# Reordering the pipelined attention steps: logits between two window sums, expert picks over two steps, row scatters one step sooner

## The diff under test

- TensorE: the turn of x2 comes first in a step, then the window sum of the first row, the logits, the window sum of the second row, the count of pairs, the turn of x, the output product and the projections.
- VectorE: `pick` 0 to 6 run at lag 9, `pick` 7 to 11 and all of `place` at lag 10; the first `multiply` comes ahead of `stats2`.
- ScalarE: the copies of x2T and the logits come right behind `norm3` and ahead of `shift_x` and the exponential; the copies of xT and of the queries come behind that of attT.
- GpSimd: `scatter` has lag 10 instead of 11, and the low parts of `w2` are gone from its list; VectorE makes all eight of them, seven behind its steps and one in the expert stage.

```diff
             run_steps(pool, NU, [(6, weigh_exp), (8, rstd3), (6, values), (7, rstd2),
-                                 (11, scatter), (14, low)], 4)
+                                 (10, scatter)], 4, NU)
...
             run_steps(v, NU, [
-                (8, stats2), (6, multiply(0)), (8, moments2), (8, split_bias), (6, multiply(1)),
-                (6, reduce_heads(0)), (11, pick(11)), (10, pick(0)), (6, reduce_heads(1)), (10, pick(1)),
-                (6, largest_score), (11, place(0)), (10, pick(2)), (6, lower), (11, place(1)),
-                (10, pick(3)), (8, residual), (11, place(2)), (10, pick(4)), (8, stats3),
-                (11, place(3)), (10, pick(5)), (8, moments3), (10, pick(6)), (6, sums),
-                (10, pick(7)), (6, denominator), (10, pick(8)), (6, invert), (10, pick(9)),
-                (10, pick(10)), (6, attention_weights), (6, values)], 4)
+                (6, multiply(0)), (8, stats2), (6, multiply(1)), (8, moments2), (8, split_bias),
+                (6, reduce_heads(0)), (10, pick(7)), (10, pick(8)), (6, reduce_heads(1)),
+                (10, pick(9)), (10, pick(10)), (6, largest_score), (10, pick(11)), (6, lower),
+                (9, pick(0)), (8, residual), (9, pick(1)), (10, place(0)), (8, stats3), (9, pick(2)),
+                (10, place(1)), (8, moments3), (9, pick(3)), (10, place(2)), (6, sums), (9, pick(4)),
+                (10, place(3)), (6, denominator), (9, pick(5)), (6, invert), (9, pick(6)),
+                (6, attention_weights), (6, values)], 4)
...
-            for u in (NU - 7, NU - 5, NU - 3):
+            for u in range(1, NU - 1, 2):
                 low_of(v, nc.vector, u)
...
             run_steps(act, NU, [(1, evac_xT_ahead), (0, norm1_ahead), (2, evac_qkv), (9, norm3),
-                                (1, evac_xT_then), (8, shift_x), (6, expo), (5, copy_q),
-                                (7, evac_attT), (9, evac_x2T), (9, evac_logits),
-                                (13, w2_high), (0, norm1_then),
-                                (0, connect)])
+                                (9, evac_x2T), (9, evac_logits), (8, shift_x), (6, expo),
+                                (7, evac_attT), (1, evac_xT_then), (5, copy_q), (13, w2_high),
+                                (0, norm1_then), (0, connect)])
...
-            def window_sum(u, k):
-
-                need(pe, s_aT, u)
-                for c in range(C):
+            def window_sum(c):
+                def stage(u, k):
+                    if c == 0:
+                        need(pe, s_aT, u)
                     pe.wait_ge(s_wvp, C * u + c + 1)
                     pe.wait_ge(s_wvd, C * u + c + 1)
...
-            run_steps(pe, NU, [(1, turn_x), (2, qkv_ahead), (7, window_sum), (9, turn_x2),
-                               (7, out_product), (9, logits), (1, qkv_then), (2, connect),
-                               (10, count_pairs)], 2, NU)
+            run_steps(pe, NU, [(2, qkv_ahead), (9, turn_x2), (7, window_sum(0)), (9, logits), (7, window_sum(1)),
+                               (10, count_pairs), (1, turn_x), (7, out_product),
+                               (1, qkv_then), (2, connect)], 2, NU)
```

More of the change, by code:

```diff
@@ L863, in scatter @@
                     send(u - 1, (k // 2 + 1) % 2, 1)
-            def low(u, k):
-                if k % 2 == 1 and not (isinstance(u, int) and u >= NU - 7):
-                    low_of(pool, nc.gpsimd, u)
             pool.wait_ge(s_cn, 15)
             run_steps(pool, NU, [(6, weigh_exp), (8, rstd3), (6, values), (7, rstd2),
-                                 (11, scatter), (14, low)], 4)
+                                 (10, scatter)], 4, NU)
             send(NU - 1, (NU // 2 + 1) % 2, 1)
@@ L1443, in turn_x @@
                 need(pe, s_xT, w)
-                need(pe, s_lgs, w - APART)
+                need(pe, s_lgs, w - APART + 1)
                 for c in range(C):
@@ L1488, in window_sum @@
                     mm.then_inc(s_ws, 1)
+                return stage
             def out_product(u, k):
@@ L1503, in turn_x2 @@
                 need(pe, s_lgs, u)
-                pe.wait_ge(s_xT, min(u + APART + 1, NU) if isinstance(u, int) else u + APART + 1)
+                pe.wait_ge(s_xT, min(u + APART, NU))
                 for c in range(C):
```

## The computation

```python
x = x + layernorm(attn(layernorm(x)))
x = x + layernorm(ffn(layernorm(x)))

# attn, per head (16 heads of 16)
scores = einsum('bhld,bhlwd->bhlw', Q, Kw) / sqrt(DH)
fw = softmax(scores) * conn
fw = fw / (fw.sum(-1, keepdims=True) + 1e-9)
out = einsum('bhlw,bhlwd->bhld', fw, Vw) @ wo.T + bo

# ffn
raw_gate = softmax(x @ gate)
topk_scores, topk_idx = top_k(raw_gate, 2)
gate_topk = mask * raw_gate / sum
h = relu(x @ W1[e] + b1[e])
out = sum over the picked e of gate_topk * (h @ W2[e] + b2[e])
```

## Baseline

| what | value |
|---|---|
| median of 3 runs | 668.41 us (667.26 to 669.96) |
| profiled execution: time, span | 668.25 us, 666.4 us |
| TensorE busy over the span | 533.9 us (80%) |
| VectorE busy | 484.4 us (73%) |
| ScalarE busy | 329.8 us (49%) |
| GpSimd busy | 337.4 us (51%) |
| 120 to 140 us: TensorE, VectorE, GpSimd busy, granted clock | 19.76, 19.13, 11.77 us, 1.00 |
| 160 to 180 us: the same | 18.86, 19.01, 15.15 us, 1.00 |
| 240 to 260 us: the same | 17.60, 18.14, 15.43 us, 0.82 |
| 260 to 280 us: the same | 10.83, 19.33, 15.00 us, 0.60 |
| 340 to 360 us: the same | 0.00, 9.71, 12.58 us, 0.50 |

### Profiler output for the unedited kernel

One profiled execution on the slowest core, in us unless ns is written; L12 is line 12 of the kernel. 1 busy time (PEld: TensorE's weight loads), 2 busy tenths in 40 slices (PEclk: granted clock), 3 DMA queues, 4 the chain that ended last, 5 costly groups with the idle time before them and its releaser, 6 DMA issues.

```text
span 666.4 us, 13643 instructions
## 1 busy us (share of the span) xinstructions
PE 533.9 (80%) x3870; PEld 495.6 (74%) x3871; DVE 484.4 (73%) x1106; ACT 329.8 (49%) x637; POOL 337.4 (51%) x374
## 2 busy tenths in 40 slices
PE   6996999999999947678502999999999999998000
PEld 2875888888898846678402999999999999998000
DVE  7559789988899988986463676666666666664493
ACT  1562344444444413131313776776767767663393
POOL 2203455557868777887772034334343433434294
PEclk9897999999999969596655999999999999999555
DMA  9336111111112121211175132222222222211793
GB/s 318 51 65 163 32 33 32 32 33 65 65 65 65 64 66 65 64 65 61 53 189 145 35 96 85 75 95 66 92 87 71 95 71 87 87 56 57 295 356 130
DMA packets 38816, 62.04 MB, mean 93 GB/s; under 512 B 9397, under 2 KB 27728, under 8 KB 38256
## 3 DMA queue, kind: packets, MB, share of 16 engines
q1 hardware_dynamic: 30144, 41.21, 20.9%
q0 software_dynamic: 6816, 18.69, 7.8%
q10 hardware_dynamic: 1808, 1.58, 1.0%
HBM read 33.10 MB, written 26.83 MB: 90 GB/s over the span
## 4 chain that ended last, share of the span: by engine, by line
PE 61%; POOL 11%; issue 11%; DVE 7%; DMA 3%; ACT 3%; DVEq 1%; SPq 0%; POOLq 0%; ACTq 0%
PE psC L1484 10%; PE psC L690 6%; PE psC L691 6%; PE psC L695 6%; PE psA L1456 5%; POOL rows_in L853 4%; PE psB L1497 3%; PE psA L671 3%; PE psA L672 3%; PE psA L673 3%; PE psB L672 3%; PE psB L673 3%; PE psB L671 3%; PE psT L640 3%; PE psC L1456 2%
## 5 line engine op out<-in xcount | busy, mean ns | idle before, releaser
L598 POOL DMA_INDIRECT rows_back<-ysb,xid x78 | 92.2, 1182 | 170.5 <-DVE xid L546 153.7
L1484 PE MATMUL psC<-con,wval 128*128 128x128 f32 x896 | 109.8, 286 | 0.1
L1484 PEld LDWEIGHTS psC<-con,wval 128*128 128x128 f32 x896 | 108.2, 202 | 0.4
L715 POOL TENSOR_TENSOR wval<-fw,V 128x1536 f32<-128x1536 f32 x32 | 89.2, 2807 | 18.4 <-DVE fw L1048 15.0
L690 PE MATMUL psC<-w2l,hTh 128*128 x312 | 84.0, 302 | 0.0
L691 PE MATMUL psC<-w2h,hTh 128*128 x312 | 77.4, 282 | 0.0
L853 POOL DMA_INDIRECT rows_in<-Q,slots x64 | 64.4, 1006 | 22.8 <-issue 22.5
L527 DVE TENSOR_TENSOR w1l<-w1r,w1h 128x1024 fp32r<-128x1024 f32 x39 | 47.8, 1225 | 30.1 <-issue 29.4
L992 DVE TENSOR_TENSOR prod<-psB,K 128x1792 f32<-128x1792 f32 x32 | 63.9, 2002 | 1.1 <-ACT psB L1350 0.9
L1004 DVE TENSOR_REDUCE raw<-prod 128x112 f32<-128x1792 f32 x32 | 63.8, 2008 | 0.0
L690 PEld LDWEIGHTS psC<-w2l,hTh 128*128 128x128 f32 x312 | 59.6, 191 | 0.0
(11 more groups left out here) (218 smaller groups left out, 1317.2 us busy)
## 6 DMA issues: line engine op xcount, KB each, us to landing
xg<-rows_in SPq DMA_DIRECT2D x39, 258.0 KB, 2.8
yp<-rows_back SPq DMA_DIRECT2D x16, 512.0 KB, 4.6
xs<-in_x SPq DMA_DIRECT2D x4, 1024.0 KB, 11.0
w1r<-in_w SPq DMA_DIRECT2D x8, 512.0 KB
w2r<-in_w SPq DMA_DIRECT2D x8, 512.0 KB, 3.8
out_x<-fin SPq DMA_DIRECT2D x8, 512.0 KB, 2.7
rows_in<-fill SPq DMA_DIRECT2D x11, 258.0 KB, 5.8
rows_back<-ysb,xid POOLq DMA_INDIRECT x78, 2.4
```

Source lines behind the costliest of these rows:

```text
L598: nc.gpsimd.indirect_dma_start(rows_back, bass.IndirectOffsetOnAxis(ap=xid[:, k, b:b + 1], axis=0), ysb[:, k, b, :], None).then_inc(s_yst[ ...
L715: return on.tensor_tensor(wval[:, c, lo * D:hi * D].rearrange("p (a d) -> p a d", d=DH), fw[:, c, lo * H:hi * H].rearrange("p (a o) -> p a ...
L1484: mm = nc.tensor.matmul(psW[:, (i * C + c) * P:(i * C + c + 1) * P], wval[:, c, w * D + i * P:w * D + (i + 1) * P], ident, start=(w == 0), ...
```

## Forecast, written ahead of the run

TensorE was taken to bound the steps until about 222 us, then the loop from VectorE's scores through count, window sum and output product to the statistics. +13 - 9 - 4.5, about zero, gave 669 us, range 660 to 679.

## Timing with the edit

Slower: a run takes 2.1% more time than it did.

The changed kernel takes 682.93 us in the median (679.82 to 683.17, 4 runs) against 668.09 us for the kernel before: 1.0207 times its time, 95% interval 1.0171 to 1.0244. It is slower by 2.1%, some 15 us; the interval lies wholly above 1, so the loss is clear of the noise, but it reaches to both sides of 2%. The profiled execution has a span of 681.3 us, against 666.4 us. (One correction to the description of the kernel before: GpSimd made four of the eight low parts of `w2` there and VectorE four, so four moved, as the prediction says.)

A forecast was written before the change was run, and what follows sets the result against it.

The forecast's parts named there:

- the steps with projections: Attention steps until about 222 us: TensorE waits 1.75 us for ScalarE's norm, 17.5 against 16.4 us; +13 us with the ninth start.
- the late steps: Five attention steps after the last projections: fall from 17.4 to 15.6 us, what VectorE and GpSimd need; about -9 us.
- the end of attention: GpSimd's scatters behind attention: one group of four less, -5.4 us, of which the logits take back 1 us.
- The main cause: Turn of x2 heads TensorE's step and waits for ScalarE's norm behind the copy of V: some 1.75 us idle per step.
- a ninth start: Beyond the eight steps with projections: some 3 us more, as shift of x and exponential stand behind the logits' copy.
- the way to slower: Late steps stay at 17.4 us, as GpSimd's own chain is as long as VectorE's: about 678 us; chance of slower 0.34.
- the four low parts of w2 moved to VectorE cost nothing: Behind attention, where VectorE is half idle: four more w2 low parts there were to cost nothing.

## Looking back

### Why the prediction was wrong

The prediction was 669 us, 660 to 679, as the sum of about +13 us in the steps with projections, -9 us in the late steps and -4.5 us at the end of attention. Measured were 682.93 us, 2.1% slower than before.

**The main cause was named, and slightly undersized.** TensorE makes sixteen window sums, one for each unit, and a step is the time from the start of one to the next. In the changed kernel TensorE's step begins with the turn of x2, which needs a norm that ScalarE's list puts behind the copy of V, and so behind the last projection of the step before. TensorE idles some 1.7 us at each of these boundaries, 13.3 us in eight of them. Forecast were steps of 17.5 us against 16.4 us; they took 17.64 us, against 16.18 us before, since only three of the eight were of the slow kind. That is +11.7 us over eight steps where +9 to +10 us were forecast. The further 3 us, forecast for a ninth start because the shift of x and the exponential now run late on ScalarE, came out as 1.9 us and from another cause, a ninth wait for the norm in front of the third window sum. One entry moved in ScalarE's list, so that the norm runs ahead of the copies, brought the steps to 15.75 us and the kernel from 682.9 to 666.2 us. This wait alone is worth 16.7 us, more than the whole slowdown of 15 us; without it the changed kernel is 0.4% faster than the one before. Moving the shift of x ahead on ScalarE, with the norm left late, kept the step at 17.64 us, so the late shift is no part of it.

**The start was missing from the sum.** The prediction treated the move of the turn of x behind the projections as neutral. For the first six units it is not: nothing stands between the turn and the next projection that would hide the turn's copy, so TensorE waits 1.94, 1.82 and 1.26 us in front of three projections, and the first window sum starts at 67.96 instead of 63.43 us. That sum also ran 8.15 instead of 6.42 us long, with a granted clock of 0.91 from 60 to 80 us against 1.00 before, and the step from it took 16.15 instead of 14.86 us, another 1.3 us; the first wait for the norm, with 1.9 us, makes up the rest of the +7.7 us at the third window sum. With the turn put back to the head of the step for those units the kernel took 677.8 us, 5.1 us less.

**The late steps were mis-sized, and this is the largest term that failed.** These are the five steps after the last projections. Forecast were -9 us: five steps of 17.4 us were to fall to 15.6 us, what VectorE and GpSimd were estimated to need. But 17.4 us was the mean of two steps; all five took 84.1 us before, 16.8 us each. And they fell only to 81.4 us, 16.3 us each: -2.7 us. The prediction took the count of pairs to be out of the loop once it stood behind the window sums, and VectorE and GpSimd to work side by side. Instead they go on waiting for each other: GpSimd waits 8.1 us in these steps for VectorE's moments, up to 2.7 us at a time, and 5.4 us for its weights, and VectorE, in every second step, still waits for the count before it can sum the exponentials. GpSimd's list, which the prediction named as the way to slower, sets the pace in two of the five: with four low parts of w2 given back to GpSimd, the two steps that held one took 20.7 and 18.3 us instead of 18.3 and 16.2 us, and the five 85.0 us. No run took the count out of the loop, so what it costs stays open.

**The end of attention was right for the issue of the scatters and wrong for their landing.** Forecast were -5.4 us for the group of four that is gone from the end, with 1 us taken back. The last scatter is issued 5.9 us earlier, relative to the last window sum. But it now comes while VectorE makes seven low parts without a break (8.04 us) and while the fills of the list ends are under way, and it lands 5.4 instead of 2.6 us after its issue; 2.7 us are given back before the expert stage. Which of the two holds it up isn't settled: with the fills moved behind the scatters it still took up to 4.5 us.

**That the four low parts of w2 moved to VectorE cost nothing was not borne out.** They reach over the last scatters, as above, and may hold them up. And taking them off GpSimd was worth something: put back there, the kernel took 688.7 us, 5.8 us more in the median. In the profiled executions it is 3.4 us more, and the late steps account for it with 3.6 us.

In numbers from the two traces: +4.5 and +3.2 us at the start, +11.7 us in the steps with projections, -2.7 us in the late ones, -5.9 us up to the last scatter, +2.7 us until its rows are read. They give +13.5 us; the last 1.4 us of the span's +14.9 us fall in the expert stage and were not followed up. Against the forecast sum of -0.5 us (+13 - 9 - 4.5), the miss of 15.4 us is 6.3 us in the late steps, 5.8 us at the start (4.5 and 1.3), 1.4 us in the expert stage, 1.3 us at the end of attention and 0.6 us in the steps with projections, with which the ninth wait for the norm is counted here. With both waits taken out the same change took 658.9 us, 1.6% less than the kernel before, so the rest of the reordering gains and its two misplaced stages turned it into a loss.

### What to carry to other kernels

When a stage is moved to the head of an in-order engine's step, look at what its producer has in its own list ahead of it: here a norm whose inputs were ready stood behind a copy that needed the last matmul of the step before. The window sum had hidden that for as long as it ran first. When a stage is moved out of one engine's way, follow what waits for its result on the others: the count left TensorE's path and stayed in VectorE's. Check the first steps of a pipeline apart from the steady ones, since there the other stages that cover a hand-over don't exist yet. And take a rate from all steps of a stretch, not from two.

### What the hardware showed that was not expected

A scatter issued by GpSimd takes 0.96 us there as a rule, but 1.78 to 1.97 us each, three in a row, while VectorE subtracts 128 x 1024 blocks that it reads from two places in SBUF. With the DMA engines nearly idle (share 0.18) the last of them took up to 4.5 us to land, against 2.6 us in the kernel before, where no such subtraction ran at that time. The kernel before shows the same on a small scale: two scatters that ran beside such subtractions took 1.38 and 1.83 us, and those between and behind them 0.96 us. The Trainium skill says in SBUF — State Buffer, section Who interferes with whom, that a VectorE instruction with two SBUF inputs contends with a GpSimd instruction that reads SBUF. The stretched scatters agree with it. The same section also reports a probe in which a `tensor_tensor` did not stall DMAs that GpSimd issues; here such an operation went with an issue twice as long, and the measurement decides. That a shared port is the cause was not isolated by a run.
